# Four moves in a two-layer sequence kernel: a rounding ahead of a silu, additions done by DMA, one expert tile fewer, a product ahead of another

**Profile.** How to read it: one execution, slowest core, us unless ns; L and a number is a source line. 1 busy time by engine, 2 the same in 40 slices (tenths; PEclk the granted TensorE clock), 3 DMA queues, 4 the chain that set the end, 5 groups by cost and what they waited for, 6 DMA issues and landing times. The chain is left out here.

```text
span 1832.5 us, 26761 instructions
## 1 busy us (share of the span) xinstructions
PE 1558.1 (85%) x8341; PEld 1247.7 (68%) x8378; DVE 1238.0 (68%) x3030; ACT 834.1 (46%) x1324; POOL 446.4 (24%) x387
## 2 busy tenths in 40 slices
PE   2599999999999999994699999996619999999960
PEld 2487878787887878773588887786616666666640
DVE  7656666566657566446788999998335666666648
ACT  4444445353444445314466686665513333333323
POOL 0110202020111111112244555555521111111123
PEclk7699999999999999997799999998859999999995
DMA  7110303020202111113000101113257111111127
GB/s 290 35 52 1 101 9 99 12 86 24 78 32 72 38 58 52 47 53 132 0 24 6 39 28 46 36 35 137 86 182 308 51 49 49 49 46 49 43 100 291
DMA packets 69252, 134.00 MB, mean 73 GB/s; under 512 B 9144, under 2 KB 46320, under 8 KB 65952
## 3 DMA queue, kind: packets, MB, share of 16 engines
q1 hardware_dynamic: 61760, 100.59, 16.2%
q0 software_dynamic: 6528, 17.97, 2.7%
q10 hardware_dynamic: 864, 14.16, 1.8%
HBM read 77.79 MB, written 54.89 MB: 72 GB/s over the span
## 5 line engine op out<-in xcount | busy, mean ns | idle before, releaser
L345 POOL CAST piece_hi<-piece 128x512 fp32r<-128x512 f32 x48 | 37.3, 778 | 616.4 <-DMA piece<-in_m_dram 616.4
L562 ACT ACTIVATE f<-bank,vecs 128x512 f32<-128x512 f32 x128 | 87.4, 689 | 216.0 <-PE bank L404 210.8
L1932 PE MATMUL bank<-experts,xT_hi 128*128 x288 | 162.7, 565 | 0.0
L1880 POOL DMA_INDIRECT expert_rows<-y,dest_i x72 | 68.7, 955 | 350.4 <-ACT y L2011 350.4
L404 PE MATMUL bank<-yt_hi,w 128*128 128x512 f32 x256 | 113.7, 444 | 41.9 <-DVE f L706 26.7
L1994 ACT ACTIVATE xT_hi<-bank 128x256 fp32r<-128x256 f32 x72 | 27.6, 384 | 214.5 <-PE bank L1906 185.4
L1933 PE MATMUL bank<-experts,xT_lo 128*128 x288 | 114.1, 396 | 0.0
L404 PE MATMUL bank<-yt_lo,w 128*128 128x512 f32 x256 | 111.1, 434 | 0.0
L1062 POOL TENSOR_TENSOR k_lo<-kg,k_hi 128x512 fp32r<-128x512 f32 x64 | 90.1, 1408 | 83.9 <-ACT kg L1323 83.2
L2054 DVE CAST xT_bf<-bank 128x256 bf16<-128x256 f32 x72 | 30.5, 424 | 115.0 <-ACT xT_hi L1994 115.0
L1957 PE MATMUL bank<-experts,hTe_hi 128*128 x288 | 104.1, 363 | 0.2
(11 more groups left out here) (415 smaller groups left out, 4922.2 us busy)
## 6 DMA issues: line engine op xcount, KB each, us to landing
experts<-expert_weights ACTq DMA_DIRECT2D x6, 2304.0 KB, 21.9
piece<-in_m_dram SPq DMA_DIRECT2D x48, 256.0 KB
expert_weights<-piece_hi SPq DMA_DIRECT2D x48, 256.0 KB, 2.0
rows<-routed_rows SPq DMA_DIRECT2D x72, 130.0 KB, 2.0
fy<-expert_rows SPq DMA_DIRECT2D x8, 1024.0 KB, 14.4
expert_weights<-piece_lo SPq DMA_DIRECT2D x48, 128.0 KB, 2.0
routed_rows<-fill SPq DMA_DIRECT2D x41, 130.0 KB, 2.4
experts<-expert_weights SPq DMA_DIRECT2D x2, 2304.0 KB, 12.0
```

The costliest lines, as they stand in the source:

```text
L345: nc.gpsimd.tensor_copy(piece_hi[:, :], piece[:, :]).then_inc(w_hi, 1)
L562: fn(f2[:, m % 2, :], ff[m % 4][:, :], ACT.Gelu, scale=vec(scale, m)).then_inc(s_out, 1)
L1880: nc.gpsimd.indirect_dma_start(expert_out, bass.IndirectOffsetOnAxis(ap=dest_i[:, u:u + 1], axis=0), y4[u][:, :], None).then_inc(e_sc[u], 16)
L1932: mm(dst[:, :], hi[:, c, :], w, start=False, stop=False)
```

**Timings so far.**

| what | us |
|---|---|
| time, median of 3 runs | 1833.79 (1831.24 to 1834.64) |
| the profiled execution, its own time | 1834.22 |
| its span | 1832.5 |
| TensorE busy | 1558.1 (85%) |
| VectorE busy | 1238.0 (68%) |
| ScalarE busy | 834.1 (46%) |
| GpSimd busy | 446.4 (24%) |

**Reference program.**

```python
# 1: gated recurrence h = (1 - z) h + z c over each sequence
# 2: feed-forward, ternary weights, hidden width 1024
h = silu(tlin(x, w1, s1)) * tlin(x, w2, s2)
h = gelu(tlin(h, h1, sh1)); h = gelu(tlin(h, h2, sh2)); y = tlin(h, w3, s3)
# 3: token mixing (wkv scan), then channel mixing
k2 = square(relu(xk @ W_key2)); r2 = sigmoid(xr @ W_recept2)
y = x + r2 * (k2 @ W_value2)          # xk, xr: mixes of h and h shifted by one token
# 4: mixture of 8 experts, the 2 best of each token, softmax of their two logits
eo = (silu(xt @ W1[e].T + b1[e]) * (xt @ W2[e].T + b2[e])) @ W3[e].T + b3[e]
y = sum over the two experts of weight * eo
```

**Patch.** It has five parts. (1) In the feed-forward ScalarE rounds hidden column 1 ahead of the silu of column 2. (2) The expert rows are added into one sum for each token by accumulating indirect DMAs, each of which waits for the one before it; the sums are cleared by 33 transfers of 128 KB during the mixing. The mixing's result goes straight to the output, and the last pass loads the sums alone, normalizes them and adds them to the output by accumulating DMAs of GpSimd. (3) 71 expert tiles are run in place of 72. (4) The receptance product of the channel mixing stands ahead of the first values product. (5) The difference of neighbouring tokens moves from GpSimd to VectorE.

```diff
-N_TILES = 2 * N_TOK // P + EXP
+N_TILES = 2 * N_TOK // P + EXP - 1
...
                 silu(0)
+                silu(1)
                 for m in range(HC):
-                    if m + 1 < HC:
+                    if m >= 2 and m + 1 < HC:
                         silu(m + 1)
-                    elif b >= 1:
+                    elif m == HC - 1 and b >= 1:
                         roots(b - 1, s_v4, s_r4, v2a[:, :], r2a[:, :])
                     act.wait_ge(s_f1, b * HC + m + 1)
                     fn(hi[:, m, :], f2[:, m % 2, :], ACT.Copy).then_inc(s_f1hi, 1)
+                    if m == 1:
+                        silu(2)
...
-                sp.dma_start(x3_blocks[:, b * TPB:(b + 1) * TPB, :], o3[:, :, :]).then_inc(c_st, 16)
+                sp.dma_start(out_blocks[:, b * TPB:(b + 1) * TPB, :], o3[:, :, :]).then_inc(c_st, 16)
+
+            def clear(n):
+                for t in range(n * TPB, (n + 1) * TPB):
+                    sp.dma_start(expert_sum[t * P:(t + 1) * P, :], zeros[:, :]).then_inc(e_cleared, 16)
...
-            def h2_step(b):
-                pool.wait_ge(c_t2, b * DC + DC)
-                for c in range(DC):
-                    pool.wait_ge(c_h2, b * DC + c + 1)
-                    nc.gpsimd.tensor_tensor(d2[:, c, :], h2T[:, c, 1:BLK + 1], h2T[:, c, 0:BLK], SUB).then_inc(c_d2, 1)
...
                 keys2(b, 2)
+                recept2(b)
                 values2(b, 0)
                 keys2(b, 3)
-                recept2(b)
...
+            def h2_step(b):
+                dve.wait_ge(c_t2, b * DC + DC)
+                for c in range(DC):
+                    dve.wait_ge(c_h2, b * DC + c + 1)
+                    tt(d2[:, c, :], h2T[:, c, 1:BLK + 1], h2T[:, c, 0:BLK], SUB).then_inc(c_d2, 1)
...
+                    h2_step(i)
                     mix(i, (0, 1))
...
             for b in range(NBLK):
-                sp.dma_start(fy[b][:, :, :].rearrange("p t d -> p (t d)"), own_rows(expert_out, b, 2)).then_inc(f_ld[b], 16)
-                sp.dma_start(fx[b][:, :, :].rearrange("p t d -> p (t d)"), own_rows(x3_dram, b)).then_inc(f_ld[b], 16)
-            for b in range(NBLK):
-                sp.wait_ge(f_done, b + 1)
-                sp.dma_start(own_rows(out, b), fx[b][:, :, :].rearrange("p t d -> p (t d)")).then_inc(f_st, 16)
+                sp.dma_start(fy[b][:, :, :].rearrange("p t d -> p (t d)"), own_rows(expert_sum, b)).then_inc(f_ld[b], 16)
...
-            def scatter(j, u):
+            def scatter(j, u, turn):
                 pool.wait_ge(e_ye, j + 1)
+                if u:
+                    pool.wait_ge(e_sc[u - 1], turn * 16 + 16)
+                elif not (isinstance(turn, int) and turn == 0):
+                    pool.wait_ge(e_sc[U - 1], turn * 16)
                 pool.sem_inc(e_pool_on)
-                nc.gpsimd.indirect_dma_start(expert_out, bass.IndirectOffsetOnAxis(ap=dest_i[:, u:u + 1], axis=0),
-                                             y4[u][:, :], None).then_inc(e_sc[u], 16)
+                nc.gpsimd.indirect_dma_start(expert_sum, bass.IndirectOffsetOnAxis(ap=dest_i[:, u:u + 1], axis=0),
+                                             y4[u][:, :], None, compute_op=ADD).then_inc(e_sc[u], 16)
...
             for b in range(NBLK):
-                pool.wait_ge(f_ld[b], 32)
-                nc.gpsimd.tensor_tensor(fy[b][:, :, 0:D], fy[b][:, :, 0:D], fy[b][:, :, D:2 * D], ADD).then_inc(f_sum, 1)
+                pool.wait_ge(f_on, b + 1)
+                pool.dma_start(own_rows(out, b), fy[b][:, :, :].rearrange("p t d -> p (t d)"), accum_op=ADD).then_inc(f_st, 16)
+            pool.wait_ge(f_st, 16 * NBLK)
...
-            def rows_out(b):
-                dve.wait_ge(f_on, b + 1)
-                tt(fx[b][:, :, :], fx[b][:, :, :], fy[b][:, :, 0:D], ADD).then_inc(f_done, 1)
```

More of the change, by code:

```diff
@@ L126, in build @@
         out_blocks = out.rearrange("(t p) d -> p t d", p=P)
-        x3_dram = nc.dram_tensor("x_after_mixing", [N_TOK, D], fp32, kind="Internal").ap()
-        x3_blocks = x3_dram.rearrange("(t p) d -> p t d", p=P)
         routed = nc.dram_tensor("routed_rows", [EXP * REGION + P, ROW], fp32, kind="Internal").ap()
         shift_dram = nc.dram_tensor("x_after_mixing_shift", [N_TOK // P, P], fp32, kind="Internal").ap()
-        expert_out = nc.dram_tensor("expert_rows", [2 * N_TOK + N_TILES * P, D], fp32, kind="Internal").ap()
+        expert_sum = nc.dram_tensor("expert_sums", [N_TOK + P, D], fp32, kind="Internal").ap()
         HI, LO = DC * FF, DC * FF // 2
@@ L155, in build @@
         taken = sb("taken", [P, EXP])
-        twice_token = sb("twice_token", [P, TPB])
+        token_no = sb("token_no", [P, TPB])
         ids_i = sb("ids_i", [P, TPB], i32)
@@ L890, in build @@
         rw = [sb(f"rw_{s}", [P, DC, BLK], fp32r) for s in ("hi", "lo")]
+        zeros = sb("zeros", [P, D])
         stage = {}
@@ L917, in build @@
         rows4 = [sb(f"rows{n}", [P, ROW]) for n in range(U)]
-        tile_row = sb("tile_row", [P, N_TILES])
         wait_for, need_reg = sb("wait_for", [P, N_TILES]), sb("need_reg", [1, N_TILES], i32)
@@ L963, in build @@
         e_ld = [nc.alloc_semaphore(f"e_rows_loaded{n}") for n in range(U)]
+        e_z0, e_cleared = sem("e_zeros_ready"), sem("e_sums_cleared")
         r_iota, r_wg = sem("r_iotas"), sem("r_gate_loaded")
@@ L988, in store @@
                 sp.wait_ge(c_z, b + 1)
-                sp.dma_start(x3_blocks[:, b * TPB:(b + 1) * TPB, :], o3[:, :, :]).then_inc(c_st, 16)
+                sp.dma_start(out_blocks[:, b * TPB:(b + 1) * TPB, :], o3[:, :, :]).then_inc(c_st, 16)
+            def clear(n):
+                for t in range(n * TPB, (n + 1) * TPB):
+                    sp.dma_start(expert_sum[t * P:(t + 1) * P, :], zeros[:, :]).then_inc(e_cleared, 16)
+            sp.wait_ge(e_z0, 1)
+            sp.dma_start(expert_sum[N_TOK:, :], zeros[:, :]).then_inc(e_cleared, 16)
             for b in range(NBLK - 2):
                 store(b)
+                clear(b)
+                if b < 2:
+                    clear(NBLK - 2 + b)
                 if b + XS < NBLK:
@@ L1023, in _ @@
             sp.wait_ge(e_shs, 16)
+            sp.wait_ge(e_cleared, 16 * (1 + NBLK * TPB))
         @block.gpsimd
@@ L1062, in squares_low @@
                     nc.gpsimd.tensor_tensor(k2[1][:, m % KS, :], kg[:, m % 2, :], k2[0][:, m % KS, :].bitcast(fp32), SUB).then_inc(c_k2lo, 1)
+            nc.gpsimd.memset(zeros[:, :], 0.0).then_inc(e_z0, 1)
             nc.gpsimd.iota(eno_i[:, :], pattern=[[1, EXP]], base=0, channel_multiplier=0).then_inc(r_iota, 1)
-            nc.gpsimd.iota(ids_i[:, :], pattern=[[2 * P, TPB]], base=0, channel_multiplier=2).then_inc(r_iota, 1)
+            nc.gpsimd.iota(ids_i[:, :], pattern=[[P, TPB]], base=0, channel_multiplier=1).then_inc(r_iota, 1)
             nc.gpsimd.memset(upper[:, :], 1.0).then_inc(r_iota, 1)
@@ L1080, in _ @@
                     residual_add(i - 1)
-                h2_step(i)
                 mix_r_low(i)
@@ L1085, in _ @@
                     nc.gpsimd.iota(tile_no_i[:, :], pattern=[[1, N_TILES]], base=0, channel_multiplier=0).then_inc(e_iota, 1)
-                    nc.gpsimd.iota(fill_i[:, :], pattern=[[0, 1]], base=2 * N_TOK - 1, channel_multiplier=1).then_inc(e_iota, 1)
+                    nc.gpsimd.iota(fill_i[:, :], pattern=[[0, 1]], base=N_TOK, channel_multiplier=1).then_inc(e_iota, 1)
                 squares_low(i)
@@ L1632, in positions @@
                     dve.wait_ge(r_sc[b % 2], (b // 2) * 16 * 2 * TPB)
-                cp(row[:, :, D:D + 1], twice_token[:, :].unsqueeze(2))
+                cp(row[:, :, D:D + 1], token_no[:, :].unsqueeze(2))
                 cp(row[:, :, D + 1:D + 2], gate0[:, :].unsqueeze(2))
@@ L1636, in positions @@
                 ts(row[:, :, D + 3:D + 4], i0[:, :].unsqueeze(2), float(EXP), None, ADD)
-                link(ts(twice_token[:, :], twice_token[:, :], float(2 * BLK), None, ADD))
+                link(ts(token_no[:, :], token_no[:, :], float(BLK), None, ADD))
                 cp(pos_i[b % 2][:, :], pos_f[:, :]).then_inc(r_pos, 1)
@@ L1648, in expert_prep @@
                 nc.vector.memset(ones8[:, :], 1.0)
-                cp(tile_no[:, :], tile_no_i[:, :])
-                early.link(ts(tile_row[:, :], tile_no_i[:, :], float(P), None, MUL))
+                early.link(cp(tile_no[:, :], tile_no_i[:, :]))
             def expert_bias():
@@ L1691, in _ @@
             cp(expert_no[:, :], eno_i[:, :])
-            cp(twice_token[:, :], ids_i[:, :])
+            cp(token_no[:, :], ids_i[:, :])
             ts(expert_no8[:, :], eno_i[:, :], -float(EXP), None, ADD)
@@ L1812, in build @@
         weight4, dw = sb("weight4", [P, U]), sb("dw", [P, U])
-        padding = sb("padding", [P, U])
-        dest_f, dest_i = sb("dest_f", [P, U]), sb("dest_i", [P, U], i32)
+        dest_i = sb("dest_i", [P, U], i32)
+        TURNS = (N_TILES + U - 1) // U
+        TAIL = N_TILES - U * (TURNS - 1)
         y4 = [sb(f"y{n}", [P, D]) for n in range(U)]
```

(98 more changed lines are left out.)

**Estimate beforehand.** TensorE bounds feed-forward and experts, TensorE with VectorE the mixing, transfers and VectorE the last pass. Feed-forward 25, tile 5, last pass 15 and mixing 5 sum to 50 us off, giving 1784 us, range 1764 to 1803.

**Effect.** The changed kernel takes 1764.16 us (median; 1761.78 to 1769.14) against 1833.6 us before (1831.24 to 1834.64). The profiled execution after took 1763.09 us, its span is 1761.4 us, 71.1 us shorter than the span before.

The account below looks back on a forecast made before the run.

Parts of the forecast that it names:

- The feed-forward's term: Feed-forward: with column 1's rounding first, TensorE's 3.8 us loss in each of seven blocks, 26.7 us, mostly goes; 25 us off.
- One tile fewer: Expert stage: scatters start 5.39 us apart, so running one tile fewer takes off 5 us.
- The last pass: Last pass, 58 us before: 4.2 MB to load and 4.2 MB to add remain; 15 us off.
- The prediction's bounds for this stretch: Last pass: 29 to 43 us at the old rate of 293 GB/s, the added 4.2 MB perhaps at double cost.
- The mixing: Mixing: receptance product fills TensorE's 12.3 us wait, VectorE gets about 1.5 us more a block; 5 us off.
- The way to the other side: Experts: accumulating scatters take over 6.2 us to land and pace all 71 tiles; about 1848 us, chance of slower 0.07.

**Why the prediction was right in direction and too high.**

**The main cause.** Of the 71 us by which the profiled span fell, 47 lie in the feed-forward, and one part made them: ScalarE rounds hidden column 1 ahead of the silu of column 2. With this part alone the kernel took 1790.4 us in place of 1834.3, 44.0 us less. Before, the rounding stood behind a silu that waited for TensorE, VectorE waited up to 8.5 us for the rounding, the output of the block before came late, and TensorE stood still for 3.8 us in each of seven blocks. The prediction read this chain rightly from the chain of waits.

**Luck.** The measured 1764.16 us lies 0.2 us above the lower end of the stated range, 1764 to 1803, and two of the four executions, 1763.1 and 1761.8 us, lie below it. The mechanism was right; that the range held the time was luck. The feed-forward's term was 22 us too small and the mixing's 5, the terms of the last pass and of the tile each 3 too large.

**The term that was mis-sized.** It priced the chain at the idle time alone, 26.7 us, and took off 25; 47.3 went. Each stall cost 6.7 us (95.5 us from block to block before, 88.8 after): 3.8 us of idle time, and about 2.7 us more because the granted clock fell from 1.00 to 0.50 and twelve matmuls behind the stall started every 0.43 us in place of 0.23. In the stall shown, 9.9 us pass from the last matmul ahead of it to the first at the old pace, where fourteen steps of 0.23 us would take 3.2. The cause of the slow matmuls was tested: with TensorE kept at work through the stall by 14 matmuls that nobody reads, those behind it ran at 0.23 us a step with a granted clock of 1.00, an undisturbed block took 92.9 us, and the kernel 1823.8 in place of 1834.3 us, though the wait stayed. The profile before had the sign of it: from 100 to 780 us the granted clock is 0.97, and on the profile's page matmuls of one shape have a mean of 444 ns in layer 1 and of 392 in the layer behind it. The Trainium skill, page "TensorE: Matmul & The Clock Gate", section "What's actually happening", says that TensorE's clock is 1.2 GHz after idleness and 2.4 GHz after work; the rows here agree. The same page of the Trainium skill, section "Wait — 56ns, not 53.3ns?", gives 426.7 and 215.7 ns between starts of matmuls of 512 columns at the two levels; the trace has 430 and 230.

**One tile fewer.** Predicted 5 us, measured 1.8 from the first rounding to the last weighted rows. A tile still takes 5.40 us in both traces, so the tile itself went. But the third tile's rows came 1.2 us later after the first's than before, some 0.9 us more were lost on the way, and the last stretch, from the last rounding to the last weighted rows, took 15.3 us in place of 13.9; in its last 5 us the granted clock was 0.66, where it was 1.00 before.

**The last pass.** Predicted 15 us, measured 12.2, by less to load and by adding in memory, as was named. After the last weighted rows the last scatter now waits 2.5 us for the one before it, and lands later. Loads then take 4.2 MB in place of 12.6; the first statistics start at 1724.94 us, 10.3 us after the last weighted rows, against 11.8 before. VectorE and ScalarE give a block every 2.5 us, and the accumulating transfers do not keep up: the last is issued at 1749.17 us, and data move until about 1755.4. From there to the end at 1761.4 us the trace shows no work of an engine and next to no transfers (the last slices, 0 0 0 5, of the rate line in the last section). These six us, which the two traces with one part put back have as well, are not explained; before the change data moved to within 2 us of the end. The prediction's bounds for this stretch, 29 to 43 us by the old rate, held the 40.2 us from the first load to the end, six idle ones among them.

**The mixing.** Predicted 5 us, measured 9.8; 8.1 of these lie between the first block's normalization and the last's (379.3 to 371.2 us). The prediction let the receptance product fill TensorE's 12.3 us of waiting for the low part of the squared keys, and charged VectorE's added work against it. The wait did vanish. With the product alone put back this stretch took 374.6 us, so its place gave 3.4 us: 4.0 us returned as a wait for a copy by ScalarE, and TensorE was busy 5.9 us longer at a granted clock of 0.97 in place of 0.99. With the token difference alone put back on GpSimd it took 369.1 us, and the whole 2.1 us lie in one block in which the granted clock was 0.94 in place of 1.00; so no cost or gain of that move is shown. The other 4.7 us, from 379.3 to 374.6, are mostly two steps from block to block of 55.7 and 56.6 us before, which are 53.5 and 54.6 us with the product put back. Two more traces with the mixing of before have them too (55.6 and 55.1, 55.7 and 56.6 us), and with the difference put back they are gone as well (53.0 and 54.0 us). So they belong to the mixing of before, and putting back either part alone does not bring them back; what removed them is not shown, and the last 1.7 us of the 9.8 were not separated either.

**The way to the other side** was a chain of accumulating scatters slower than the tiles. It was not slower: where a scatter waited for the one before it, the two were issued 4.4 to 4.8 us apart (1712.76 and 1717.17 us at the end of the chain), below the tile's 5.4. The one exception is the first, which took 12.9 us to land beside weight loads that kept the DMA engines at nine tenths; the chain had caught up by the twelfth scatter. GpSimd waited 30.3 us for earlier scatters in all, up to 12.1 us at one time, and TensorE never waited for it. The prediction added 0.95 us of issue to 2.4 of landing, but landing counts from the start of the issue: before the change the last scatter is issued at 1774.35 us, and the loads that wait for it start at 1776.85. The margin was larger than that sum said.

**What to carry to other kernels.**

A short stall of TensorE can cost more than its idle time: look at the length of the matmuls that follow the wait, not at the wait alone. Here 3.8 us of idleness cost 6.7. It is not a fixed factor: waits of 2.3 to 2.4 us cost 2.4 to 2.5 us where the granted clock stayed at 1.00, and 4.0 to 4.2 where it fell. A wait that one engine's fixed order of work creates on another can be taken away by swapping two instructions on a third; it is found by following the chain of waits two steps back. And a wait that is filled is not worth its length: 12.7 us of waiting gave 3.4 us, since part came back as another wait and part as slower matmuls.

**What the runs showed of the hardware.**

Accumulating transfers to memory ran at about half of plain ones. In the last pass, slices of the DMA view show 180 to 214 GB/s with the DMA engines at nine tenths while blocks are added to the output, against 390 to 450 GB/s for the plain loads before and 399 to 420 for those after. The accumulating blocks went through GpSimd's software queue (q0 in the profile) and the loads through a hardware queue (q1), so how much of the difference is the addition is not separated. An accumulating scatter of 128 rows took 1.55 us to issue and 3.8 us to land in the median, a plain one 0.95 and 2.4; both are issued by GpSimd.

```profile
GB/s 23 11 0 85 0 0 75 9 0 41 44 0 57 28 95 418 418 420 420 399 418 161 148 204 180 201 214 182 206 203 211 209 201 204 209 98 0 0 0 5
...
out_dram<-fy POOLq DMA_DIRECT2D x8, 512.0 KB, 6.0
```

(The first line is the rate in 40 slices of 1700 to 1762 us after the change, the second an issue: count, size, median us to landing.) The Trainium skill, page "DMA: Bandwidth & Descriptors", section "Two DMAs through the same engine are not ordered", says that a transfer which reads what an earlier one writes must wait for its semaphore; that is why the scatters form a chain. No run here shows what would happen without it.

The feed-forward of one program varied by up to 8.6 us between kernels that share it, by whether GpSimd's rounding of expert weights falls on VectorE's normalization of the next block: two such meetings, with normalizations of 2.70 and 2.75 us in place of 1.38, made two intervals 4.0 and 4.2 us longer, though TensorE waited only 2.4 us in each. In the profile of the changed kernel the one normalization of this kind (2.58 us) that TensorE waited for, by 1.8 us, lies in the first block, ahead of the intervals.

Whether such a wait brings the clock down differed. Five waits of 2.3 to 2.4 us for normalized rows lie in intervals of the runs. The windows around them are, with the rounding alone moved (one), with the 14 matmuls put into the stall (two), and with the difference put back on GpSimd (two):

```profile
553.00:557.00 4.00, 3.39 (x19) 3.00 (x20) 3.90 (x10) 1.45 (x2) 0.00 (x0) 1.00 0.51 166
...
388.00:392.00 4.00, 3.61 (x15) 3.08 (x16) 3.90 (x9) 1.45 (x2) 0.00 (x0) 0.69 0.50 164
578.00:582.00 4.00, 3.91 (x22) 3.40 (x23) 3.90 (x8) 1.45 (x2) 0.45 (x1) 1.00 0.51 164
...
372.00:376.00 4.00, 3.21 (x13) 2.77 (x14) 3.90 (x9) 1.66 (x3) 0.18 (x1) 0.69 0.51 163
554.00:558.00 4.00, 3.41 (x13) 3.11 (x14) 3.47 (x9) 1.56 (x2) 0.00 (x0) 0.57 0.50 168
```

Where the granted clock (third number from the end) stayed at 1.00, the interval was 2.4 and 2.5 us longer than its neighbours; where it fell, 4.1, 4.0 and 4.2 us. What decides between the two is not shown.
